# Row statistics on ScalarE, a new order of work on three engines, and routing weights carried in the stored rows

### What does this kernel compute?

```
kv = ctx @ W_k.T + b_k
sim = (layernorm(x) @ kv) @ kv.T * scale        # 512 x 512 for each batch
sim = (sim - mean) * rsqrt(var + EPS) * gamma + beta
x1 = x + tanh(g_xattn) * softmax(sim)
h = layernorm(x1)
shared = ffn(h, shared_w1, shared_w2)           # ffn: (h1 * silu(h2)) @ w2
aff = sigmoid(h @ gate_w + bias)
# each token names its 2 best experts; each expert keeps its best 292 of the tokens that named it
routed[sel] += ffn(h[sel], routed_w1[e], routed_w2[e]) * aff[sel, e]
out = x1 + tanh(g_ffn) * (shared + routed)
```

### What was edited?

It has four parts.

1. **Order.** The calls on TensorE, ScalarE and VectorE up to the gather are set in a new order, and the PSUM banks of the front, the gate and the shared expert are assigned anew for it. The loads of x and the shared weights change places on SP's queue; gamma, beta, the gate weights and the bias are loaded from POOL's queue instead of ScalarE's, and ScalarE runs one exponential on a dummy at the start.
2. **Row statistics and rows on ScalarE.** The mean of a row of x1 is the mean of x plus tanh(g)/512, since a softmax row sums to one. So `row_stats` goes; ScalarE sums the squares of (x1 - mean) in `row_squares`, VectorE makes the variance in one small instruction, POOL makes the inverse root and one more product, and ScalarE writes the normalised rows as one Identity with scale and bias (`row_normal`). VectorE takes over from POOL the lower parts of the shared weights and of the first expert's.
3. **Weights in the stored rows.** `h_rows` gets 8 more columns. ScalarE makes the sigmoid weights of all experts for all tokens (`routed_weights`), SP stores them into those columns, and the gather brings them along; `NV` falls from 5 to 2, the POOL work on weight parts goes, and `take_weights` copies an expert's weights out of the gathered rows. POOL waits for this store (`st_w`) before its first gather.
4. **Shared sums over x1.** ScalarE writes the shared sums into `xs`, over x1, once x1 is stored to `out` (`st_x`); the two buffers `ys` and the waits for them go.

The core of the diff:

```diff
-NV = 5
+NV = 2
+HW = D + 8
-        h_dram = nc.dram_tensor("h_rows", [T, D], F32, kind="Internal").ap()
+        h_dram = nc.dram_tensor("h_rows", [T, HW], F32, kind="Internal").ap()
...
+            sp.wait_ge(r_w, 1)
+            sp.dma_start(h_dram.rearrange("(t p) d -> p t d", p=P)[:, :, D:HW], wrow[:, :, :]).then_inc(st_w, 16)
...
+            def row_normal(b):
+                act.wait_ge(e_rh, b + 1)
+                if 0 < b < NB - 1:
+                    act.wait_ge(p_hT, KD * b)
+                    act.wait_ge(st_h, 16 * b)
+                for t in range(TT):
+                    at = b * TT + t
+                    nc.scalar.activation(rows_of(b)[:, t, :], tile_of(at), ACT.Identity, bias=nmr[:, at:at + 1],
+                                         scale=rh[:, at:at + 1]).then_inc(e_h, 1)
+
+            def row_squares(b, tiles):
+                for t in tiles:
+                    at = b * TT + t
+                    act.wait_ge(e_x1, at + 1)
+                    nc.scalar.activation(junk[:, t, :], tile_of(at), ACT.Square, bias=nmean[:, at:at + 1],
+                                         accum_out=ssx[:, at:at + 1]).then_inc(e_ssx, 1)
...
             def shared_rows(f, t):
-                i = 2 * f + t // 2
-                if t % 2 == 0 and i >= 2:
-                    act.wait_ge(st_y[i % 2], 16 * (i // 2))
+                if t == 0:
+                    act.wait_ge(st_x[f], 16)
                 act.wait_ge(p_y, TT * f + t + 1)
-                nc.scalar.activation(ys[i % 2][:, t % 2, :], bank[t][:, :], ACT.Copy, scale=gt[:, 1:2]).then_inc(e_y, 1)
+                nc.scalar.activation(tile_of(f * TT + t), shared_down_bank(f, t)[:, :], ACT.Copy, scale=gt[:, 1:2]).then_inc(e_y, 1)
...
+            def routed_weights():
+                act.wait_ge(e_z, NB)
+                nc.scalar.activation(wt[:, :, :].rearrange("p e t -> p (e t)"), z[:, :, :].rearrange("p e t -> p (e t)"),
+                                     ACT.Tanh, scale=0.5)
...
-            lower_w1(0, w1s, (0, 1))
             inverse_root_scores(0)
-            lower_w1(0, w1s, (2, 3))
-            lower_w2(0, w2s, (0, 1))
...
-            def row_stats(b):
-                for t in range(TT):
-                    v.bn_stats(bnh[:, t, :], tile_of(b * TT + t))
...
+            def row_variance(b):
+                dve.wait_ge(e_ssx, TT * b + TT)
+                v.tensor_scalar(vh[:, of(b)], ssx[:, of(b)], 1.0 / D, EPS_LN, ALU.mult, ALU.add).then_inc(e_vh, 1)
...
+            def take_weights(e):
+                v.tensor_copy(wslot[e % 2][:, 0:GE - 1], xg[e % 2][:, :, D + e])
+                v.tensor_copy(wslot[e % 2][:, GE - 1:GE], xg_tail[e % 2][:, D + e:D + e + 1]).then_inc(f_w, 1)
```

More of the change, by code:

```diff
@@ L501, in _ @@
-            pe.wait_ge(e_z, 3)
-            gate(3)
-            logits(3)
-            for t in range(TT):
-                down(1, t)
             def count(r):
@@ new lines, in slot_products @@
+            def slot_products():
+                for c in range(2):
+                    pe.wait_ge(r_hot, c + 1)
+                    for t in range(NT):
+                        of_slot = place[:, t // TT, c * NV:(c + 1) * NV, :, :].rearrange("p n g (e t) -> p (n g e) t", t=TT)
+                        last = nc.tensor.matmul(slots_ps, hot[:, c, t // TT, :, t % TT], of_slot[:, :, t % TT],
+                                                start=c == 0 and t == 0, stop=c == 1 and t == NT - 1)
+                last.then_inc(r_slot, 1)
@@ new lines, in _ @@
+            up(0, 1, 1)
+            pe.wait_ge(e_hT, 6)
+            pe.wait_ge(e_hT, 8)
+            up(1, 0, 0)
+            up(1, 0, 1)
+            rows_back(2, 0)
+            pe.wait_ge(e_g, 2)
+            rows_back(2, 1)
+            pe.wait_ge(e_u, 3)
+            gate(1)
+            pe.wait_ge(e_g, 3)
+            pe.wait_ge(w2_lo, 2)
+            down(0, 0)
+            logits(1)
+            pe.wait_ge(e_hT, 9)
+            rows_back(2, 2)
+            pe.wait_ge(e_hT, 10)
+            rows_back(2, 3)
@@ new lines, in _ @@
+            pe.wait_ge(e_z, 2)
+            up(1, 1, 0)
+            pe.wait_ge(e_y, 1)
+            down(0, 1)
+            pe.wait_ge(e_hT, 11)
+            up(1, 1, 1)
+            pe.wait_ge(e_hT, 12)
+            gate(2)
+            pe.wait_ge(e_scaled, 13)
+            rows_back(3, 0)
+            pe.wait_ge(e_scaled, 14)
+            rows_back(3, 1)
+            pe.wait_ge(e_scaled, 15)
+            rows_back(3, 2)
+            pe.wait_ge(e_scaled, 16)
+            rows_back(3, 3)
+            logits(2)
@@ new lines, in _ @@
+            pe.wait_ge(e_g, 4)
+            gate(3)
+            logits(3)
+            pe.wait_ge(e_u, 4)
+            up(2, 0, 0)
+            pe.wait_ge(e_y, 2)
+            down(0, 2)
+            pe.wait_ge(e_z, 3)
+            up(2, 0, 1)
+            pe.wait_ge(c_start, 3)
+            pe.wait_ge(e_z, 4)
+            count(0)
+            pe.wait_ge(e_hT, 13)
+            up(2, 1, 0)
+            count(1)
+            pe.wait_ge(e_hT, 14)
+            down(0, 3)
+            count(2)
+            pe.wait_ge(e_hT, 15)
@@ L739, in _ @@
             keys_copy(0)
-            for j in range(3):
-                x_copy(0, j)
+            x_copy(0, 0)
+            x_copy(0, 1)
+            x_copy(0, 2)
             keys_back_copy(0)
@@ L988, in _ @@
             gather(1)
-            for i in range(2):
-                pool.wait_ge(st_y[i], 16 * NB)
+            pool.wait_ge(st_y, 32 * NB)
             for e in range(E):
```

1076 lines of the change are left out of this document (580 added, 496 removed).

### Where does the old version spend its time?

How to read it: one execution, slowest core, us unless ns; L and a number is a source line. 1 busy time by engine, 2 the same in 40 slices (tenths; PEclk the granted TensorE clock), 3 DMA queues, 4 the chain that set the end, 5 groups by cost and what they waited for, 6 DMA issues and landing times.

```text
span 316.4 us, 3732 instructions
## 1 busy us (share of the span) xinstructions
PE 249.0 (79%) x1277; PEld 191.6 (61%) x1277; DVE 190.6 (60%) x446; ACT 133.5 (42%) x282; POOL 105.6 (33%) x103
## 2 busy tenths in 40 slices
PE   1796953997799929977939999527999999999940
PEld 1544322573477618845828878416997887987820
DVE  0357997548835896868795778622454845846200
ACT  0556661447172526345202113502376665665320
POOL 5025402002000200222872013181366866862550
PEclk9998895899799977999987999955999999999995
DMA  5992000700480049095080506279247897844632
GB/s 141 320 396 84 2 0 0 267 0 0 177 289 1 0 154 310 2 179 219 4 133 0 201 0 97 40 235 247 76 57 253 147 288 212 177 99 54 75 40 36
DMA packets 23025, 39.63 MB, mean 125 GB/s; under 512 B 3132, under 2 KB 5308, under 8 KB 23008
## 3 DMA queue, kind: packets, MB, share of 16 engines
q1 hardware_dynamic: 14992, 26.28, 23.4%
q0 software_dynamic: 6096, 12.57, 22.9%
q10 hardware_dynamic: 1920, 0.56, 0.7%
HBM read 22.64 MB, written 16.77 MB: 125 GB/s over the span
## 4 chain that ended last, share of the span: by engine, by line
PE 45%; DVE 29%; ACT 8%; issue 6%; DVEq 4%; DMA 2%; ACTq 2%; POOL 2%; POOLq 0%
PE bank L321 25%; PE bank L316 7%; PE bank L354 4%; DVEq L1013 4%; PE bank L512 4%; DVE hit L1219 3%; DVE prob L1040 2%; DVE prob L1046 2%; DMA xg_tail<-h_rows,tok 2%; ACT yr L847 2%; PE bank L385 2%; DVE xs L1057 2%; DVE bnh L1063 2%; DVE bnx L1018 1%; DVE h L1077 1%
## 5 line engine op out<-in xcount | busy, mean ns | idle before, releaser
L1002 POOL DMA_INDIRECT out<-yr,tok x21 | 36.1, 1718 | 31.0 <-ACT yr L847 26.7
L910 POOL TENSOR_TENSOR rh<-vh,mhalf 128x4 f32<-128x4 f32 x4 | 4.0, 1008 | 88.6 <-DVE vh L1068 88.6
L321 PE MATMUL bank<-hT_hi,w1s_hi 128*128 128x512 f32 x64 | 27.7, 433 | 0.0
L321 PE MATMUL bank<-hT_lo,w1s_hi 128*128 128x512 f32 x64 | 26.0, 407 | 0.0
L321 PE MATMUL bank<-hT_hi,w1s_lo 128*128 128x512 f32 x64 | 26.0, 406 | 0.0
L648 ACT ACTIVATE gT_hi<-gf 128x292 fp32r<-128x292 f32 (+1 forms) x22 | 11.3, 514 | 34.6 <-DVE gf L1098 22.2
L979 POOL DMA_INDIRECT xg<-h_rows,tok x14 | 16.5, 1176 | 18.5 <-issue 12.4
L321 PE MATMUL bank<-hgT_hi,w1r_hi 128*128 128x292 f32 x64 | 20.3, 317 | 1.5 <-DVE hgT_lo L1317 1.5
L321 PE MATMUL bank<-w2s_hi,gT_hi 128*128 128x512 f32 (+1 forms) x50 | 20.3, 406 | 0.0
L847 ACT ACTIVATE yr<-bank,wslot 128x512 f32<-128x512 f32 (+1 forms) x21 | 14.0, 686 | 13.7 <-PE bank L321 13.7
L321 PE MATMUL bank<-hgT_lo,w1r_hi 128*128 128x292 f32 x64 | 19.8, 309 | 0.0
(11 more groups left out here) (183 smaller groups left out, 675.1 us busy)
## 6 DMA issues: line engine op xcount, KB each, us to landing
w_raw<-in_L_ffn_routed_w SPq DMA_DIRECT2D x7, 1024.0 KB
xs<-in_x SPq DMA_DIRECT2D x4, 1024.0 KB, 13.7
h_rows<-h SPq DMA_DIRECT2D x4, 1024.0 KB, 6.0
out<-xs SPq DMA_DIRECT2D x4, 1024.0 KB, 8.0
out<-ys POOLq DMA_DIRECT2D x8, 512.0 KB, 7.0
w_raw<-in_L_ffn_routed_w SPq DMA_DIRECT2D x7, 512.0 KB
ctxb<-in_ctx SPq DMA_DIRECT2D x4, 256.0 KB, 7.5
w_raw<-in_L_ffn_shared_w SPq DMA_DIRECT2D x1, 1024.0 KB
```

What stands on the lines that cost most here:

```text
L321: last = nc.tensor.matmul(out_ap, w, m, start=first and n == 0, stop=final and n == len(todo) - 1)
L1002: g_.indirect_dma_start(rows, index(e, g), yr[e % 2][0:GSZ[g], g, :], None, bounds_check=T - 1, compute_op=ALU.add).then_inc(scat[e % 2], 16)
```

### How long did it take before?

| | |
|---|---|
| median of 3 runs | 317.17 us (316.46 to 317.56) |
| the profiled execution: its own time | 318.24 us |
| its span, first to last instruction | 316.4 us |
| mean granted clock of TensorE | 0.914 of full speed |
| busy: PE / PEld | 249.0 / 191.6 us |
| busy: DVE / ACT / POOL | 190.6 / 133.5 / 105.6 us |

### Faster or slower?

The kernel now needs 12.9% less time.

| | before | changed |
|---|---|---|
| median, same chip | 317.37 us (316.46 to 319.46, 4 runs) | 276.75 us (276.63 to 277.11, 4 runs) |
| ratio | | 0.8714, interval 0.867 to 0.8758 |
| the profiled execution / its span | 318.24 / 316.4 us | 276.63 / 274.9 us |
| granted clock, mean | 0.914 | 0.961 |

What follows compares the result with a forecast made beforehand. The prediction took the order of the chain, with no engine full, to bound the first part. First part 115, routing 52.8, gather 14.1 less 1.0, experts 99.4 plus 1.0 made a 281.3 us span, so median 282, range 269 to 301.

Steps and rivals of the forecast that it cites:

- the period: First part, between VectorE's score scalings: 26.7 us would become 19.5, from ScalarE's 18.4 plus one for waits.
- its lower end: First part at 102 us: TensorE's 16.5 as the period between scalings, and no hand-overs.
- 99.7 busy: First part: TensorE's busy time falls from 108.1 us to 99.7 as up and down products move behind the last logits.
- The rival of dear instructions: ScalarE's 32 new squares and normalised rows cost over 1.7 us each, so slower; 326 at 2.0 each; chance 0.02.
- The hole: Routing: TensorE's 5.2 us wait for a 6634 ns VectorE comparison goes, and 2.1 us of slow up product after it.
- the weights in the rows: Routing: removing three of five place planes is worth tenths, hidden under TensorE's pieces.
- gather 1 slip: Experts: two stores waiting for down products delay gather 1 by some 4 us; cost 0 to 3, taken as 1.0.
- The six down products behind the slot products: Gather wait: 8.4 us of down products run while TensorE was idle, ending some 3 us before the gather.
- The small stores: Rival before the first gather: the weights' store of 2048 pieces of 32 B holds it up; 289 us, chance 0.05.
- The waits: Rival in the first part: waits stay because early ScalarE instructions hold other batches; period 24 to 26, 297 us, chance 0.20.
- A better fit: Rival in the first part: no hand-overs, so it takes 102 to 106 us; 270 in all, chance 0.08.
- sign of being wrong: TensorE's or ScalarE's first-part waits over 35 us again, or POOL's first gather over 2 us after the token numbers.

Runs made afterwards that it cites:

- before_subs_dve: The kernel before, with only POOL's six subtractions for the first expert's weights moved to VectorE behind the token numbers: 310.93 us, 0.9767 of the kernel before.
- gather1_first: The changed kernel, with gather 1 issued on POOL right behind gather 0, ahead of three accumulating stores: 273.11 us, 0.8613 of the kernel before.
- gather1_loads_late: The changed kernel with gather 1 right behind gather 0, and SyncE loading expert 2's weights only after gather 1 landed: 271.28 us, 0.8558 of the kernel before.
- early_stores: The changed kernel with the first expert's weights split earlier, gather 1 behind gather 0, and batch 1's two shared-row stores earlier on POOL: 266.86 us, 0.8395.
- downs_ahead: The changed kernel, with the six down products put ahead of the slot products again: 280.6 us, 0.8857 of the kernel before.
- pool_subs: The changed kernel, with the six subtractions for the first expert's weights back on POOL during the comparisons: 274.52 us, 0.8656 of the kernel before.

### Why was the prediction right, and where its terms were not?

*The first part: right in kind, 9.5 us too long.* The last chain was 26.2 us, predicted 26.6. The first scaling came at 25.8, not 28, and the 2 us of hand-overs were not there. The largest miss is the period: 17.84, not 19.5, which is 5.0 us over the three of them. The prediction took it from ScalarE's line, 18.4 us, and added one for waits. The three periods and the last chain, columns as in the earlier trace rows:

```profile
25.83:44.77 18.94, 15.26 (x56) 7.89 (x57) 14.42 (x43) 17.47 (x44) 2.54 (x3) 1.00 0.01 3
44.77:62.78 18.01, 16.90 (x86) 12.24 (x84) 14.37 (x33) 16.28 (x41) 2.12 (x3) 1.00 0.32 117
62.78:79.36 16.58, 16.42 (x68) 10.76 (x67) 13.63 (x29) 15.56 (x39) 2.22 (x4) 1.00 0.34 126
79.36:105.50 26.14, 23.61 (x123) 18.77 (x122) 18.25 (x39) 20.35 (x42) 1.21 (x2) 1.00 0.80 282
```

ScalarE is busy for 16.4 us of a period on the average, not 18.4. The lengths of its instructions between 25.83 and 79.36, accumulators aside, do add up to 18.4 for each period; but in the record instructions that stand back to back overlap, and the prediction added most of them up at their full lengths. TensorE is busy for 16.2, as forecast (16.5), and in the third period for 16.42 of 16.58: there TensorE sets the time and not ScalarE, which is the case that the prediction kept for its lower end.

TensorE's "99.7 busy" was misread too; it is not in the sum of 115, but in the upper end of the range. The prediction subtracted pieces from a busy time that was measured at a mean clock of 0.92. 108.11 x 0.92 is 99.5 at the full clock; less the 8.4 us of pieces that moved out that is an estimate of 91.1, and 90.1 was measured. The low clock came with the waiting and went with it, so the two should not have been kept as separate terms.

Both parts of the change in this stretch paid: order 23.3 us, the offload 14.0 in that order. What the prediction did not see is that the offload alone, in the one placing in the old order that was tried, costs 9.5.

*ScalarE's new instructions* were underpriced: 24.4 us busy for 20.0, above the bounds of 19 to 23. The bound from rows was too low because the nearest rows had at most one column operand and a normalised row has two. The Trainium skill, "ScalarE: Activation LUTs", section "What ACT_TABLE_LOAD costs", gives 186 ns + 0.833 ns per element and about 93 ns for each per-partition operand, which is an estimate of 798 ns for two such operands and 512 elements; the trace agrees, with 803. ScalarE's busy time still came to 81.90 for the forecast 81, by errors that cancel: gate work and shared rows took 2.6 us out of the part and not 4, but the overlap grew. ScalarE's groups add up to 72.7 us before and 98.5 now, for 64.9 and 81.9 busy. Being idle for over 23 of 105.5 us it could carry this. The rival of dear instructions needed 1.7 us each.

*Routing: 48.9 for 52.8.* The hole was worth 7.3 us by the prediction and 7.8 alone in before_subs_dve. Another 3.5 us lie between that kernel and the changed one. The term that was too small is the weights in the rows, priced at "tenths": TensorE's slot products fell to 1.7 us and VectorE's place planes to 1.6, where that kernel has 3.3 and 2.7, which is 2.7 us in line on the way to the token numbers. Its one wait of 2.0 us for a comparison, with POOL making weight parts meanwhile, is the likely rest. This is read from the two traces; no run takes out this part of the change alone.

*Gather and experts: 120.5 for 113.5.* The prediction saw gather 1 slip, at 0 to 3 us, and took 1.0; it was 4.3 by gather1_first. That is the larger part. It also missed a step of the change: the moved subtractions release SyncE's next load. The prediction followed them on POOL and VectorE only, and not to the queue that waits for them. The load alone is the smaller part, 2.3 us by gather1_loads_late; in before_subs_dve, with two stores near the gathers and not six, a late load cost 1.7 at most. In the changed kernel the load, the stores and two gathers met with all DMA engines full. The Trainium skill, "DMA: Bandwidth & Descriptors", section "Issuing engines are not separate DMA queues", has it that DMAs issued from several engines run on the same 16 DMA engines and interleave; by that a load on SyncE's queue can delay a gather on POOL's, and the runs agree: holding that load back gave those 2.3 us on top of the queue's 4.3, and early_stores, which moves load, gather and stores, 11.6 us in the two stretches together. The six down products behind the slot products, counted as wholly hidden, are worth 1.9 us net over the three stretches of downs_ahead (3.9 by the medians, on different chips) and not 8.4; that the stores, which these products hold back, are the reason fits the runs above, but was not tested by itself.

*The rivals.* The small stores did not hold the gather: the 64 KB of weights, in 2048 pieces of 32 B, left at 135.22 and landed in 2.9 us, 16 us ahead of the token numbers.

```profile
h_rows<-wrow SPq DMA_DIRECT2D x1, 64.0 KB, 2.9
```

The waits did not stay. "A better fit", 270 from a first part of 102 to 106, is what the first part did; the bunched transfers took the difference back. So the span of 281.3 against 274.9 is a sum of 9.5 and 3.9 us too many and 7.0 too few. That 282 came within 2% of 276.75 is in part luck: the errors had opposite signs, and none of the three sums was nearer than 3.9 us.

*The signs that it named.* No comparison over 1 us (380 ns at most), the down products behind the slot products and expert 0 some 14 us after the tokens (14.8) came as named; scalings 19 to 20 us apart, logits near 115 and tokens 53 us later did not. Neither sign of being wrong showed: TensorE is idle for 15.4 and ScalarE for 23.6 us of the first part, and the first gather starts 1.1 us after the token numbers.

### What carries over to other kernels?

When work moves between engines, follow each of its semaphores to the queue that waits on it: a subtraction that is off the critical path can be what releases the next weight load, and a load that is late in one place collides with transfers in another. Moving work to an idle engine and reordering are not separate gains; the same move was worth 14 us in the order made for it and cost 9.5 in the old one, at the one placing tried there. Before subtracting work from a TensorE busy time, bring that time to the clock that the new order will have; and when an engine's line is added up, count instructions that stand back to back by the distance of their starts, not by their lengths.

### What did the runs show of the hardware that was not expected?

- VectorE and POOL on SBUF: with four POOL subtractions in a row, of 2.17 us, one VectorE comparison took 6.6 us; with at most three in a row, of 1.3 to 1.8 us (pool_subs), no comparison took over 1.4, and the longest of the VectorE instructions that were held took 2.12.
- 2048 pieces of 32 B landed in 2.9 us on an otherwise quiet stretch (DMA share 0.19), less than the 4.3 us of a 1 MB store of rows.
- A first indirect gather is issued 1.1 us after the token numbers are written, whether POOL was busy just before (changed kernel: 155.49 after 154.39) or idle (early_stores: 157.82 after 156.72).
